# Two-block graph attention: in the second block a head's last chunk is multiplied tile by tile between a later head's features, and the next weights are made in three buffers beside the third chunk's elu

## The edit

For heads k = 0 and 1 chunk 3 of head k is taken out of the run of chunks: its tile 0 comes right after chunk 2, and its tile t + 1 ahead of the features of head k + 2 for tile t. For k = 2 the order on TensorE stays. VectorE and ScalarE start the weights of head k + 1 before the elu of chunk 2: two tiles of `sub`, one of `mul`, then the scaling of chunk 2, then the rest of its elu among further weight steps. Exponential and product are made in place in three ring buffers instead of two and two. The elu of chunks 2 and 3 of heads 0 and 1 holds its values in ring buffer 3 and its exponential in `hl_out`, the buffer that the stores to DRAM read, so that exponential waits for the earlier stores; for k = 2 both of these elus use `wf`. The scaling of chunk 3 of heads 0 and 1 moves to the end of the weights loop.

```diff
+        BESIDE_ELU = [HA + k * CC + c for k in range(HB - 2) for c in (CC - 2, CC - 1)]
...
             for k in range(HB):
                 joint = k in (0, HB - 1)
-                for c1 in range(1 if joint else 0, CC):
+                for c1 in range(1 if joint else 0, CC if k + 2 >= HB else CC - 1):
...
                         chunk(k, c1, t)
+                if k + 2 < HB:
+                    chunk(k, CC - 1, 0)
                 if k + 1 < HB:
                     for t in range(T + 1):
                         if t < T and k + 2 < HB:
+                            if t + 1 < T:
+                                chunk(k, CC - 1, t + 1)
                             head_features(k + 2, t)
                         if t >= 1:
                             chunk(k + 1, -1, t - 1)
...
         def elu_in(n, at):
-            return (wf[:, 0:N], wf[:, N:2 * N]) if n == ELU_W else (ring[:, at, :], ring[:, at + 1, :])
+            if n in (ELU_W - 1, ELU_W):
+                return wf[:, 0:N], wf[:, N:2 * N]
+            if n in BESIDE_ELU:
+                return ring[:, 3, :], hl_out[:, :, :].rearrange("p a n -> p (a n)").bitcast(F32)
+            return ring[:, at, :], ring[:, at + 1, :]
...
             def elu_exp(n, width, g, at):
                 v, e = elu_in(n, at)
+                if n in BESIDE_ELU:
+                    out_free(act, n)
                 act.wait_ge(v_done, n + 1)
...
# ScalarE
+            def exp_next(g, t):
+                x_ = ring[0:P, t % 3, :]
+                act.wait_ge(sub_done, subs(g) + t + 1)
+                nc.scalar.activation(x_, x_, ACT.Exp, bias=al_low[0:P, g % 2, t:t + 1]).then_inc(exp_done, 1)
+
+            def high_next(g, t):
+                act.wait_ge(mul_done, g * T + t + 1)
+                a_free(act, g, t)
+                nc.scalar.activation(ahl[0:P, 0, t, :], ring[0:P, t % 3, :], ACT.Copy).then_inc(hi_done, 1)
...
-                for c in range(1, CC - 1):
-                    elu(n + c)
+                elu(n + 1)
+                if k + 1 == HB:
+                    elu(n + 2)
+                    continue
+                g = G1 + k + 1
+                exp_next(g, 0)
+                exp_next(g, 1)
+                elu_exp(n + 2, 128, n + 2, 0)
+                elu_relu(n + 2, 128, n + 2, 0)
+                high_next(g, 0)
+                elu_high(n + 2, 128, 0)
+                exp_next(g, 2)
+                act.wait_ge(ul_done, n + 3)
...
-                if k + 1 < HB:
-                    weights_of(G1 + k + 1, beside)
+                for t in range(LAG, T + LAG):
+                    if t == LAG:
+                        high_next(g, 1)
+                    if t < T:
+                        exp_next(g, t)
+                    if t <= T:
+                        high_next(g, t - 1)
+                    beside(t)
...
# VectorE
+            def sub_next(g, t):
+                if t == 0:
+                    dve.wait_ge(pb_in, 16 * rows(g))
+                if t >= 3:
+                    dve.wait_ge(lo_done, HL[g] * T + t - 2)
+                nc.vector.scalar_tensor_tensor(out=ring[0:P, t % 3, :], in0=p_b[0:P, 0, :],
+                                               scalar=al_rest[0:P, g % 2, t:t + 1], in1=p_b[0:P, 1, :],
+                                               op0=ALU.add, op1=ALU.max).then_inc(sub_done, 1)
+
+            def mul_next(g, t):
+                dve.wait_ge(exp_done, g * T + t + 1)
+                e = ring[0:P, t % 3, :]
+                nc.vector.scalar_tensor_tensor(out=e, in0=e, scalar=1.0, in1=counts[0:P, t, :],
+                                               op0=ALU.min, op1=ALU.mult).then_inc(mul_done, 1)
+
+            def low_next(g, t):
+                dve.wait_ge(hi_done, HL[g] * T + t + 1)
+                nc.vector.tensor_tensor(ahl[0:P, 1, t, :], ring[0:P, t % 3, :], ahl[0:P, 0, t, :],
+                                        ALU.subtract).then_inc(lo_done, 1)
...
-                for c in range(CC - 1):
-                    elu(n + c)
+                elu(n)
+                elu(n + 1)
+                if k + 1 == HB:
+                    elu(n + 2)
+                    continue
+                g = G1 + k + 1
+                sub_next(g, 0)
+                sub_next(g, 1)
+                mul_next(g, 0)
+                scale_of(n + 2)
+                mul_next(g, 1)
+                sub_next(g, 2)
+                elu_sum(n + 2, 128, 0)
+                low_next(g, 0)
+                elu_low(n + 2, 128, 0)
+                dve.wait_ge(ul_done, n + 3)
 
                 def beside(t):
+                    if t == T + 1 and k + 2 < HB:
+                        scale_of(n + 3)
                     if t >= LAG and k + 2 < HB:
                         head_low(k + 2, t - LAG)
...
                     if k + 2 == HB and t == 4:
-                        dve.wait_ge(chunk_done, ELU_W - HA + 1)
-                        elu_scale(ELU_W, 128, 3 * ((5 * (HB - 2) + CC) % 2), 0)
+                        scale_of(ELU_W)
...
-                if k + 1 < HB:
-                    weights_of(G1 + k + 1, beside)
+                for t in range(LAG, T + LAG):
+                    if t < T:
+                        sub_next(g, t)
+                    if t <= T:
+                        mul_next(g, t - 1)
+                    if t < T + 2:
+                        low_next(g, t - 2)
+                    beside(t)
```

More of the change, by code:

```diff
@@ L1900, in _, with scale_of, elu @@
                 link(nc.vector.tensor_tensor(own, own, by[0:P, 0:P], op))
-            def elu(n):
+            def scale_of(n):
                 dve.wait_ge(chunk_done, n - HA + 1)
                 elu_scale(n, 128, 3 * ((5 * ((n - HA) // CC) + 1 + (n - HA) % CC) % 2), 0)
+            def elu(n):
+                if n not in BESIDE_ELU:
+                    scale_of(n)
                 elu_sum(n, 128, 0)
```

## The computation

```python
def _gat_layer(x, src, dst, W, a_src, a_dst, b, heads, d_out, concat):
    N = x.shape[0]
    h = (x @ W).reshape(N, heads, d_out)
    as_n = jnp.einsum('nhd,hd->nh', h, a_src)
    ad_n = jnp.einsum('nhd,hd->nh', h, a_dst)
    e = jax.nn.leaky_relu(as_n[src] + ad_n[dst], NEG_SLOPE)
    e_max = jax.lax.stop_gradient(jax.ops.segment_max(e, dst, num_segments=N))
    ex = jnp.exp(e - e_max[dst])
    denom = jax.ops.segment_sum(ex, dst, num_segments=N)
    alpha = ex / (denom[dst] + 1e-16)
    msg = alpha[:, :, None] * h[src]
    out = jax.ops.segment_sum(msg, dst, num_segments=N)
    out = out.reshape(N, heads * d_out) if concat else out.mean(axis=1)
    return out + b
...
    h = _gat_layer(x, src, dst, W1, a1_src, a1_dst, b1, HEADS, HID, True)
    h = jax.nn.elu(h)
    out = _gat_layer(h, src, dst, W2, a2_src, a2_dst, b2, 1, OUT_DIM, False)
```

## Baseline

| | |
|---|---|
| time, median of 3 runs | 1688.58 us (1687.0 to 1690.87) |
| profiled execution | 1674.38 us, span 1672.4 us |
| PE busy | 1421.2 us (85%) |
| PEld busy | 976.1 us (58%) |
| DVE busy | 1165.8 us (70%) |
| ACT busy | 621.6 us (37%) |
| POOL busy | 123.8 us (7%) |
| granted TensorE clock, mean | 0.923 |
| chain that ended last | PE 52%, DVE 23%, DMA 10%, issue 7%, ACT 6% |

### One profiled run, no edit

The page is one execution under the profiler, slowest core; times in us unless marked ns, Lnnn a source line. Parts: engine busy times, 40 slices in busy tenths (PEclk is TensorE's granted clock), DMA queues, the critical chain, the costliest instruction groups (busy, mean ns, idle before and its releaser), DMA issues.

```text
span 1672.4 us, 21239 instructions
## 1 busy us (share of the span) xinstructions
PE 1421.2 (85%) x7734; PEld 976.1 (58%) x7734; DVE 1165.8 (70%) x1764; ACT 621.6 (37%) x772; POOL 123.8 (7%) x199
## 2 busy tenths in 40 slices
PE   5889972787877889699999988899897899998897
PEld 3567662444444468578767544455453458886686
DVE  7788858899999748797347466866767531115974
ACT  3245433577666621161114334534535330000510
POOL 6000000111111100000001000100000010000010
PEclk9999995887888979789899999999998999999899
DMA  3135404788887835114333328267255272110042
GB/s 100 39 111 182 157 2 91 153 171 174 166 177 158 177 97 166 56 29 133 99 103 95 92 75 131 91 113 113 88 87 78 58 175 103 65 44 22 1 120 74
DMA packets 104222, 174.06 MB, mean 104 GB/s; under 512 B 55057, under 2 KB 72265, under 8 KB 101640
## 3 DMA queue, kind: packets, MB, share of 16 engines
q1 hardware_dynamic: 86952, 86.33, 22.3%
q0 software_dynamic: 17184, 86.55, 21.2%
HBM read 130.60 MB, written 38.50 MB: 101 GB/s over the span
## 4 chain that ended last, share of the span: by engine, by line
PE 52%; DVE 23%; DMA 10%; issue 7%; ACT 6%; DVEq 1%; POOL 1%; ACTq 0%; SPq 0%; POOLq 0%
PE PS L775 15%; PE PS L985 10%; PE PS L1070 8%; PE PS L778 7%; DVE ring L1625 5%; PE PS L816 4%; DMA pool_buf<-p_rows 4%; DVE ring L1685 3%; DVE areg L1760 3%; DVE ring L1675 3%; DMA h1s<-hl_out 3%; PE PS L854 2%; DMA pool_buf<-p_b 2%; PE PS L883 2%; DVE areg L1691 1%
## 5 line engine op out<-in xcount | busy, mean ns | idle before, releaser
L1070 PE MATMUL PS<-areg,hreg 125*128 125x375 f16 (+1 forms) x1440 | 270.0, 346 | 13.6 <-DVE pool_buf L1712 9.3
L985 PE MATMUL PS<-hreg,areg 125*125 125x385 f16 (+1 forms) x1200 | 209.8, 335 | 14.3 <-ACT areg L1244 13.0
L1070 PEld LDWEIGHTS PS<-areg,hreg 125*128 125x128 f16 x1440 | 140.6, 99 | 136.3 <-issue 13.4
L883 PE MATMUL PS<-areg,hreg 125*128 125x375 f32 (+1 forms) x480 | 192.1, 558 | 24.7 <-DVE areg L1760 24.6
L985 PEld LDWEIGHTS PS<-hreg,areg 125*125 125x125 f16 x1200 | 166.4, 140 | 56.3 <-issue 13.3
L883 PEld LDWEIGHTS PS<-areg,hreg 125*128 125x128 f32 x480 | 95.7, 206 | 116.8 <-issue 62.4
L1813 DVE CUSTOM_DVE_ANT_0 pool_buf<-PS,pool_buf 125x768 bf16<-125x768 f32 x40 | 36.7, 955 | 134.4 <-ACT hreg L1398 116.8
L775 PE MATMUL PS<-pool_buf 128*125 128x512 f16 x360 | 116.0, 392 | 16.0 <-DVE hreg L1888 15.3
L816 PE MATMUL PS<-areg 128*125 x528 | 109.2, 349 | 17.6 <-issue 10.2
L1237 ACT ACTIVATE ring<-ring,al_low 125x1250 f32<-125x1250 f32 x60 | 80.3, 1338 | 104.4 <-DVE ring L1675 104.1
L1549 DVE TENSOR_SCALAR areg<-areg,p_b 128x1250 f16 x176 | 96.1, 589 | 26.6 <-PE PS L816 17.4
(11 more groups left out here) (204 smaller groups left out, 2260.1 us busy)
## 6 DMA issues: line engine op xcount, KB each, us to landing
pool_buf<-p_rows POOLq DMA_DIRECT2D x39, 610.4 KB, 11.0
pool_buf<-x1t POOLq DMA_DIRECT2D x38, 375.0 KB, 3.4
p_b<-p_rows SPq DMA_DIRECT2D x10, 1250.0 KB, 6.4
hreg<-in_L_gnn_W SPq DMA_DIRECT2D x48, 256.0 KB, 4.9
h1s<-hl_out SPq DMA_DIRECT2D x28, 312.5 KB, 7.7
ring<-h1s POOLq DMA_DIRECT2D x10, 875.0 KB, 4.7
pool_buf<-in_L_gnn_W SPq DMA_DIRECT2D x32, 192.0 KB, 6.0
w2b_s<-pool_buf SPq DMA_DIRECT2D x32, 192.0 KB, 6.7
```

The costliest lines, as they stand in the source:

```text
L883: last = nc.tensor.matmul(PS[:, bank + q, 0:w], h0[0:P, t, g, :], a32[0:P, t, c:c + w], start=t == 0, stop=t == T - 1)
L985: last = nc.tensor.matmul(PS[0:P, b + i, 0:w], ahl[0:P, la, t, d * P:(d + 1) * P], hl2[0:P, lh, t, c:c + w], start=begin and la + lh == 0, ...
L1070: last = nc.tensor.matmul(PS[:, bank + q, 0:w], lhs, ahl[0:P, l, t, c:c + w], start=t == 0 and i == 0, stop=t == T - 1 and i == len(terms) ...
```

## Timing with the edit

Run time went down by 0.59%.

The changed kernel took 1676.8 us, the median of ten runs (1669.98 to 1681.6), beside 1687.03 us (1681.19 to 1691.71) for ten runs of the kernel before: a ratio of 0.9941, 95% interval 0.9923 to 0.9960, or 10.2 us less.

What follows compares the result with a forecast made beforehand. TensorE was taken as full during the chunks, VectorE as pacing the features. Savings of 6 us in heads 0 and 1 and 6 us in head 2 gave 1688.6 - 12 = 1676.6; predicted 1676.5 us, range 1667 to 1686.

Steps and rivals of the forecast that it cites:

- Head 2: Stage of head 2: three tiles under way before chunk 3 is scaled, so TensorE stands less; 6 us saved.
- an earlier scaling of chunk 3: In head 2, chunk 3 scaled near 1280 instead of up to 1287.51, about 7 us earlier.
- an earlier last weight tile: In head 2, the last weight tile comes about 6 us earlier, which sets the saving of 6 us.
- Heads 0 and 1: Chunk 3 spread between the features removes TensorE's idle time late in the stage; some 3 us saved per head, 6 in both.
- what stays at the start: Start of heads 0 and 1: the exponential of chunk 2 needs the earlier store; TensorE runs dry for about 4.5 us.
- TensorE's stops: Early in heads 0 and 1, TensorE runs dry about 4.5 us by the time the first features are emptied, near 1160.
- weight tile 0: Start of the stage priced for heads 0 and 1: ready near 1153, with chunk 2 ended at 1139.84.
- the case for a slower kernel: Heads 0 and 1: store wait delays weights and features' banks, clock halves after stalls; 8 us more per head, 1692; slower 0.10.
- The start in head 0: Head 0 was given the same start and saving as head 1: dry about 4.5 us, some 3 us saved.
- The wait for the store of chunk 1's result to DRAM: Heads 0 and 1: chunk 2's exponential now needs the earlier store, landed at 1147.5, so first weights are ready near 1153.
- The sum of 12 us: Whole kernel: 6 us from heads 0 and 1 together plus 6 us from head 2, off 1688.6 us.

## Review

### Why the prediction was right in sum and wrong for heads 0 and 1

The kernel went from 1687.0 to 1676.8 us, and the main cause of the gain is head 2, where no features follow: its stage became 6.4 us shorter. There VectorE makes all of the next weights, and TensorE stood 9.3 us until VectorE came to scale chunk 3. The change lets VectorE do weight steps before chunk 2 is scaled and inside the waits of its elu, so the rest of its queue moves forward. The scaling of chunk 3 in the kernel before:

```profile
1285.87 1.58 DVE L1712 TENSOR_TENSOR pool_buf<-PS,zb 128x500 f32<-128x500 f32 x3
```

The first weights, the scalings of chunks 2 and 3 and TensorE's wait in the changed kernel:

```profile
1267.43 2.95 DVE L1973 SCALAR_TENSOR_TENSOR ring<-p_b,al_rest 125x1250 f32<-125x1250 f32 x2 [3.91 <-DMA p_b<-p_rows]
...
1271.79 1.58 DVE L1750 TENSOR_TENSOR pool_buf<-PS,zb 128x500 f32<-128x500 f32 x3
...
1289.02 1.58 DVE L1750 TENSOR_TENSOR pool_buf<-PS,zb 128x500 f32<-128x500 f32 x3
...
1290.65 3.23 PE L1071 MATMUL PS<-areg,hreg 125*128 125x500 f16 x9 [5.00 <-DVE pool_buf L1750]
```

Chunk 2 ended near 1269.2, so chunk 3 was scaled 19.8 us after it, against 1285.87 - 1260.08 = 25.8 us before. TensorE's wait fell from 9.3 to 5.0 us, and the stretch from 61.4 to 55.5 us. With this part alone the kernel ran at 0.9949 (0.9929 to 0.9968) of the time before; with the elu of chunk 2 put back ahead of the weights, everything else kept, at 1.0004 (0.9987 to 1.0021).

Point by point:

- Head 2, predicted 6 us by an earlier scaling of chunk 3 (7 us) and an earlier last weight tile (6 us): right, in the mechanism and nearly in the size. Both came 6 us earlier, counted from the end of chunk 2, and the stage took 85.8 to 87.7 us in three traces with the early start, against 92.8 to 93.9 us in five without it, 6.4 us by the means.
- Heads 0 and 1, predicted 3 us each, 6 us together: wrong. With them alone changed the ratio was 0.9997 (0.9975 to 1.0018), and the two stages together took 250.3 and 250.4 us in the two traces of the new order, against 248.9 to 252.4 us in three of the old one. The step that failed is the pricing of what stays at the start: it counted TensorE's stops (4.5 us per head) at their length and the matmuls behind them at full speed. In head 1 the idle time did fall by 2.8 us, almost the 3 us forecast, but the granted clock went from 1.00 to 0.95 and the busy time of the same work rose from 60.45 to 63.40 us, which took it all back. The path to the stops was foreseen well: counted from chunk 2's end, weight tile 0 was forecast after 13 us and came after 15 us. The halved clock was named only in the case for a slower kernel, not in the sum.
- The start in head 0, priced by the rows of head 1: also wrong. The kernel before had a stop of its own there, 4.8 us for a bank of the features, with the clock at 0.98. In the changed kernel the two stops were 7.4 and 2.9 us, the clock fell to 0.89, and the stage became 1 us longer.
- The wait for the store of chunk 1's result to DRAM, predicted to delay chunk 2's exponential: it did, by 3.7 us in head 1 (from the end of the scaling at 1154.44 to 1158.17), but it is no price of the new order alone. Cutting that store shortened heads 0 and 1 by 7.8 us together in the new order and by 6.6 us in the old one, and with it cut the two orders were level, 242.6 and 242.4 us.
- The sum of 12 us against 10.2 us measured: it was close in part by luck, since the 6 us that heads 0 and 1 did not give were partly made up by time that no stage accounts for. Between the marks the traces show 6.4 us for head 2; the interval of the timed ratio reaches from 6.7 to 13 us. What lies between 6.4 and 10.2 us was not attributed to a row.

TensorE's new order by itself cost 0.65% (0.41% to 0.90%): chunk 3 had been the work that covered the wait for the first weights. Moved behind, it left TensorE standing 13.3 and 7.9 us, and the early weights of heads 0 and 1 only bring that back to zero. That the lowered clock after the stops is what keeps head 1 level is read from the busy times. The stretch from chunk 2's end to the next head's first chunk was 63.4 us busy at clock 0.95 in the changed kernel and in the one with heads 0 and 1 alone changed, and 60.4 to 60.5 us at 1.00 in four traces with the old order. In head 0 it is less clean, as the old order also stops there for 4.5 to 4.8 us: it was 61.9 to 63.2 us busy at 0.98 to 0.95 in three traces, against 63.5 and 64.4 us at 0.91 and 0.89 in the new order. No run removed the stops while it kept the order.

The load of `p_b`, the rows from which the next head's weights are made, was one more new wait. VectorE stood 3.9 us for it in each of the three heads, and as the scaling of chunk 2 stands behind the first weights in VectorE's order, it came 2.6 us (head 2), 4.0 us (head 1) and 8.2 us (head 0) after the chunk's end. With the store cut it still came 8.2 us late in head 0, so this load is a rival to the clock for what holds the new order back there. No run loaded `p_b` earlier, and that question stays open.

### What to carry to other kernels

Filling a busy engine's waits with work of the next stage pays where that engine's queue ends the stage: here weight steps ahead of and inside one elu gave 6 us, and the spare buffer without the earlier start gave none. Where the other engine sets the end, idle time that is moved from many short waits into two long ones is not gained: price each stop on TensorE with the slower matmuls behind it, and look at busy time and granted clock of the stretch, not at idle time alone. Before moving a block of work away, ask which latency it was covering.

### What the runs showed of the hardware

In head 1 of the kernel before, seven waits of 0.5 to 1.7 us between the features and one of 2.2 us behind them, 8.4 us of idle time in all, left the granted clock of the stretch at 1.00. In the changed kernel two stops of 2.5 and 3.1 us, 5.6 us in all, went with a clock of 0.95 and 2.95 us more busy time. Less idle time in fewer and longer pieces took the same time in the end.

The price of one and the same wait also varied. In the old order of VectorE and ScalarE the features of heads 0 and 1 end with a wait of TensorE of 2.2 us. In seven of ten such places the 23.8 us of work behind it ran at a granted clock of 1.00; in three it ran at 0.93 and took 25.5 us. That is 1.7 us of the difference between traces of the same code.

The stores of a chunk to DRAM took longer to land than a load four times their size. The DMA issues of the changed kernel between 1140 and 1162 us (KB each, median us from issue to landing):

```profile
p_b<-p_rows SPq DMA_DIRECT2D x1, 1250.0 KB, 6.4
...
h1s<-hl_out SPq DMA_DIRECT2D x2, 312.5 KB, 13.3
```

The store writes rows of 125 f16 values, 250 bytes each, behind the load in the same queues. The Trainium skill, page "DMA: Bandwidth & Descriptors", section "Why small descriptors are slow (HBM only)", names a fixed overhead of about 3 cycles per packet, 27% for a descriptor of 256 bytes. The 13.3 us beside 6.4 us point the same way, but no run here parts that overhead from the wait behind the load.
